# Value steps in two pieces, and new order tables, in a causal attention kernel

## The edit

A value step is issued as pieces: a full or first diagonal step (FULL, D0) as two of 256 columns, D1 as the two parts that it had, D2 as one. Each piece has a place of its own. Places of units, turns and value pieces now count in eighths of a bank; those of one bank are issued in the order of their eighths. The tables are new: units move to earlier places, and value steps and saves move too. (288 eighths are the 36 banks of a quad; rows of UNIT and TURN count from the start of the quad before, rows of VALUE from that of the quad itself.)

```diff
+PIECES = {FULL: 2, D0: 2, D1: 2, D2: 1}
+PARTS_OF_BANK = 8
 UNIT_BANK = [
...
-    [4, 5, 7, 8, 9, 9, 12, 14, 15, 16, 18, 19, 21, 23, 25, 27, 28, 29, 30, 31, 32, 35],
-    [0, 2, 4, 5, 7, 9, 10, 12, 14, 16, 17, 18, 18, 20, 22, 23, 25, 26, 27, 28, 30, 31],
...
-    [-3, -1, 1, 3, 4, 7, 7, 10, 12, 14, 15, 17, 17, 21, 22, 24, 26, 28, 29, 32, 33, 35],
+    [16, 32, 41, 64, 72, 88, 96, 120, 128, 136, 137, 144, 168, 168, 168, 168, 170, 184, 193, 216, 225, 240],
+    [-32, -23, -16, -7, 1, 24, 33, 56, 57, 64, 73, 88, 97, 112, 121, 136, 152, 161, 176, 184, 192, 208],
...
+    [-47, -32, -23, 0, 9, 32, 41, 57, 64, 80, 89, 104, 113, 121, 136, 137, 160, 169, 184, 193, 209, 225],
 ]
 TURN_BANK = [
...
-    [23, 39],
+    [57, 264],
 ]
 VALUE_BANK = [
...
-    [16, 19, 23, 27, 32, 36, 38, 39, 42, 44],
-    [12, 15, 17, 21, 24, 27, 30, 38, 38, 38],
+    [(112, 120), (136, 160), (168,), (192, 208), (224, 240), (248, 256), (264, 272), (288, 296), (312, 328), (328,)],
+    [(64, 64), (96, 112), (120,), (144, 144), (160, 168), (192, 200), (216, 232), (264, 272), (280, 280), (280,)],
 ]
 SAVE_BANK = [
...
-    [24, 44],
-    [18, 45],
+    [21, 41],
+    [15, 45],
 ]
-SPLIT_BANK = [[-3, 2], [-25, -5], [-17, -6], [-8, -8], [-25, -25], [-21, -21], [-12, -12], [-31, -6]]
+SPLIT_BANK = [[-3, 1], [-25, -5], [-33, -9], [-34, -9], [-33, -7], [-32, -6], [-31, -7], [-32, -7]]
...
-            def values(i, s):
+            def values(i, s, c):
...
                 if kind in (FULL, D0):
-                    pieces = [(kb, 0, HALF, 0)]
+                    b, q0, q1, pitch, at = kb, 256 * c, 256 * c + 256, HALF, 256 * c
...
+                for j in range(QUAD):
+                    src = ring[:, s % P_RING, j * pitch + at:j * pitch + at + q1 - q0]
+                    mm = pe.matmul(psV[32 * j:32 * j + 32, q0:q1], va[:, b, j, :], src,
+                                   start=(s == FIRST[i][hf] and c == 0), stop=(s == LAST[i][hf] and c == PIECES[kind] - 1))
+                if c == PIECES[kind] - 1:
+                    mm.then_inc(pv_done, 1)
...
             def beside(n):
+                for at in range(PARTS_OF_BANK * n, PARTS_OF_BANK * (n + 1)):
...
+                            for c in range(PIECES[STEPS[i][s][0]]):
+                                if VALUE_AT[i][s][c] == at:
+                                    values(i, s, c)
```

More of the change, by code:

```diff
@@ L70, with place @@
 AHEAD = None
+PARTS_OF_BANK = 8
 UNIT_BANK = [
-    [AHEAD, AHEAD, AHEAD, AHEAD, AHEAD, AHEAD, AHEAD, AHEAD, AHEAD, AHEAD, AHEAD, AHEAD, AHEAD, AHEAD, AHEAD, AHEAD, AHEAD, AHEAD, AHEAD, AHEAD, AHEAD, 38],
[7 rows of a table removed]
+    [AHEAD, AHEAD, AHEAD, AHEAD, AHEAD, AHEAD, AHEAD, AHEAD, AHEAD, AHEAD, AHEAD, AHEAD, AHEAD, AHEAD, AHEAD, AHEAD, AHEAD, AHEAD, AHEAD, AHEAD, AHEAD, 288],
[7 rows of a table added]
 ]
 TURN_BANK = [
[L82 to L88, removed]
-    [23, 39],
+    [AHEAD, 328],
+    [169, 281],
+    [57, 233],
+    [57, 257],
+    [56, 273],
+    [57, 272],
+    [64, 256],
+    [57, 264],
 ]
 VALUE_BANK = [
[8 rows of a table removed]
[8 rows of a table added]
 ]
 SAVE_BANK = [
-    [24, 50],
-    [22, 44],
-    [18, 45],
-    [18, 45],
-    [19, 47],
-    [20, 49],
-    [24, 44],
-    [18, 45],
+    [24, 43],
+    [20, 46],
+    [21, 46],
+    [22, 46],
+    [21, 45],
+    [21, 47],
+    [21, 41],
+    [15, 45],
 ]
-SPLIT_BANK = [[-3, 2], [-25, -5], [-17, -6], [-8, -8], [-25, -25], [-21, -21], [-12, -12], [-31, -6]]
+SPLIT_BANK = [[-3, 1], [-25, -5], [-33, -9], [-34, -9], [-33, -7], [-32, -6], [-31, -7], [-32, -7]]
 LATE_SPLIT = [[-2, 10, 27], [-2, 19, 28], [-2, 29, 50], [19, 59, 59]]
 LATE_BANK = [[6, 30], [9, 30], [32, 54], [55, 62]]
-def place(i, bank):
-    return -1 if bank is AHEAD else NBANKS * i + bank
+def place(i, at):
+    return -1 if at is AHEAD else PARTS_OF_BANK * NBANKS * i + at
 UNIT_AT = [[place(i - 1, b) for b in UNIT_BANK[i]] for i in range(QUADS)]
 TURN_AT = [[place(i - 1, b) for b in TURN_BANK[i]] for i in range(QUADS)]
-VALUE_AT = [[place(i, b) for b in VALUE_BANK[i]] for i in range(QUADS)]
-SAVE_AT = [[place(i, b) for b in SAVE_BANK[i]] for i in range(QUADS)]
-RING_TURNS = sorted(n for row in TURN_AT for n in row if n >= 0)
+VALUE_AT = [[[place(i, b) for b in step] for step in VALUE_BANK[i]] for i in range(QUADS)]
+SAVE_AT = [[NBANKS * i + b for b in SAVE_BANK[i]] for i in range(QUADS)]
+TURN_BEHIND = [[-1 if at < 0 else at // PARTS_OF_BANK for at in row] for row in TURN_AT]
+RING_TURNS = sorted(n for row in TURN_BEHIND for n in row if n >= 0)
 def ring_place(i, n):
@@ L133, in turn_place @@
 def turn_place(i, hf):
-    at = TURN_AT[i][hf]
+    at = TURN_BEHIND[i][hf]
     return at + 1 + RING_TURNS.index(at)
@@ L751, in beside @@
                     for hf in ORDER[i]:
-                        if TURN_AT[i][hf] == n:
+                        if TURN_BEHIND[i][hf] == n:
                             save_maxima(i, hf)
@@ L1028, in shifted @@
                 mm.then_inc(b_filled, 1)
-            def values(i, s):
+            def values(i, s, c):
                 kind, hf, kb = STEPS[i][s]
-                if kind == FULL:
+                if c == 0 and kind == FULL:
                     pe.wait_ge(exp_done, ring_place(i, BANK_END[i][s] - 1) + 1)
-                else:
+                elif c == 0:
                     pe.wait_ge(masked, i * NMASKS + MASK_END[i][s])
-                if s == FIRST[i][hf]:
+                if c == 0 and s == FIRST[i][hf]:
@@ L1038, in values @@
                     wait(pe, ot_saved, 2 * i + ORDER[i].index(hf))
-                if s == 0:
+                if c == 0 and s == 0:
                     pe.wait_ge(va_ready, 2 * i + 1)
-                if kind == D0 and hf == 1:
+                if c == 0 and kind == D0 and hf == 1:
                     pe.wait_ge(va_ready, 2 * i + 2)
                 if kind in (FULL, D0):
-                    pieces = [(kb, 0, HALF, 0)]
+                    b, q0, q1, pitch, at = kb, 256 * c, 256 * c + 256, HALF, 256 * c
@@ L1045, in values @@
                 elif kind == D1:
-                    pieces = [(4 * hf + 1, P, HALF, 0), (4 * hf + 3, 3 * P, HALF, 3 * P)]
+                    b, q0, q1, pitch, at = ((4 * hf + 1, P, HALF, HALF, 0), (4 * hf + 3, 3 * P, HALF, HALF, 3 * P))[c]
                 else:
[L1048 to L1053, removed]
@@ L1054, in values @@
-                mm.then_inc(pv_done, 1)
-            def beside(n):
[L1057 to L1068, removed]
+                    b, q0, q1, pitch, at = 4 * hf + 2, 2 * P, HALF, 256, 0
@@ new lines, in values @@
+                for j in range(QUAD):
[4 more added lines that the diff above has]
+                    mm.then_inc(pv_done, 1)
+            def beside(n):
+                for at in range(PARTS_OF_BANK * n, PARTS_OF_BANK * (n + 1)):
+                    for i in range(QUADS):
+                        for u in range(NUNITS):
+                            if UNIT_AT[i][u] == at:
+                                scores(i, u)
+                    for i in range(QUADS):
+                        for hf in ORDER[i]:
+                            if TURN_AT[i][hf] == at:
+                                turn_in_ring(i, hf)
+                    for i in range(QUADS):
+                        for s in range(NSTEPS):
+                            for c in range(PIECES[STEPS[i][s][0]]):
+                                if VALUE_AT[i][s][c] == at:
+                                    values(i, s, c)
```

## The program it belongs to

```python
x  = L0_attn_x                       # (2, 1024, 128) float32
xn = layernorm(x)                    # over the last axis, eps 1e-5
Q, K, V = heads(xn @ wq.T), heads(xn @ wk.T), heads(xn @ wv.T)   # 16 heads of 8
Q, K = rope(Q), rope(K)
scores = where(causal, Q @ K.T / sqrt(8), -inf)
out  = softmax(scores) @ V
ffn  = (xn @ CB.T) * (SCB / 127) + bias
y    = x + out @ wo.T + ffn
```

## Where the time went without the edit

| what | us |
|---|---|
| median of 3 runs | 247.66 |
| lowest and highest | 246.38, 249.35 |
| the profiled execution, its own time | 246.22 |
| its span in the profile | 244.4 |
| TensorE busy in the span | 229.0 |
| VectorE busy | 215.5 |
| ScalarE busy | 186.2 |
| GpSimd busy | 105.1 |

### One profiled run, no edit

One profiled execution on the slowest core, in us unless ns is written; L12 is line 12 of the kernel. 1 busy time (PEld: TensorE's weight loads), 2 busy tenths in 40 slices (PEclk: granted clock), 3 DMA queues, 4 the chain that ended last, 5 costly groups with the idle time before them and its releaser, 6 DMA issues.

```text
span 244.4 us, 10075 instructions
## 1 busy us (share of the span) xinstructions
PE 229.0 (94%) x4278; PEld 132.6 (54%) x4278; DVE 215.5 (88%) x590; ACT 186.2 (76%) x368; POOL 105.1 (43%) x169
## 2 busy tenths in 40 slices
PE   6788698989999999999999999999999999999983
PEld 6355353245356665555557556655675556565352
DVE  6998589999999999999998999899999998996064
ACT  2176712379989896889879888998898899989951
POOL 5488829619457485492323043105400540162030
PEclk9999999999999999999999999999999999999999
DMA  6835567200212723450045004500740130010523
GB/s 181 259 115 183 194 178 205 56 4 7 68 46 82 223 72 111 139 152 4 4 151 137 4 3 135 156 3 17 238 123 4 45 92 3 5 44 7 146 72 89
DMA packets 15877, 22.94 MB, mean 94 GB/s; under 512 B 1988, under 2 KB 10564, under 8 KB 15832
## 3 DMA queue, kind: packets, MB, share of 16 engines
q1 hardware_dynamic: 15764, 22.29, 30.3%
q10 hardware_dynamic: 68, 0.02, 0.0%
HBM read 13.70 MB, written 8.39 MB: 90 GB/s over the span
## 4 chain that ended last, share of the span: by engine, by line
PE 70%; DVE 19%; ACT 4%; issue 3%; POOL 2%; POOLq 0%; DVEq 0%; ACTq 0%
PE psV L1052 22%; PE psA L970 21%; PE psB L978 20%; DVE prod L851 14%; ACT ring L732 2%; PE psA L924 2%; PE psA L1094 1%; PE psB L957 1%; PE psB L952 1%; DVE prod L813 1%; ACT ot L667 1%; DVE rot L820 1%; POOL rstd L491 1%; DVE stats L777 1%; POOL ring L576 1%
## 5 line engine op out<-in xcount | busy, mean ns | idle before, releaser
L851 DVE CUSTOM_DVE_ANT_0 prod<-psA,cmask 128x128 f32<-128x128 f32 (+7 forms) x256 | 177.5, 754 | 12.1 <-PE psA L970 10.5
L732 ACT ACTIVATE ring<-psB 128x512 f32<-128x512 f32 x288 | 153.4, 605 | 20.6 <-PE psB L978 18.3
L978 PE MATMUL psB<-qs,ks 128*32 128x512 bf16 (+15 forms) x1536 | 105.2, 313 | 0.2
L970 PE MATMUL psA<-ks,qs 128*32 128x512 bf16 (+12 forms) x1536 | 95.5, 314 | 3.6 <-DVE mx L851 2.7
L1052 PE MATMUL psV<-ring,va 128*32 128x512 f32 (+3 forms) x768 | 79.6, 487 | 0.3 <-POOL ring L576 0.3
L978 PEld LDWEIGHTS psB<-qs,ks 128*32 128x32 bf16 x1536 | 49.5, 96 | 40.6 <-ACT ring L732 19.2
L576 POOL TENSOR_SCALAR_AFFINE_SELECT ring<-ring 128x512 f32<-128x512 f32 x64 | 39.3, 635 | 42.0 <-ACT ring L732 41.9
L970 PEld LDWEIGHTS psA<-ks,qs 128*32 128x32 bf16 x1536 | 37.8, 95 | 35.1 <-DVE mx L851 23.4
L1052 PEld LDWEIGHTS psV<-ring,va 128*32 128x32 f32 x768 | 26.8, 109 | 11.5 <-issue 4.5
L556 POOL CAST shifts<-mx 128x16 bf16<-128x16 f32 x16 | 3.1, 196 | 65.1 <-DVE mx L851 65.1
L851 DVE DVE_READ_ACCUMULATOR2_ANT mx<- 128x1 f32 x256 | 21.3, 83 | 0.0
(11 more groups left out here) (98 smaller groups left out, 154.0 us busy)
## 6 DMA issues: line engine op xcount, KB each, us to landing
qs<-q_scratch SPq DMA_DIRECT2D x16, 288.0 KB
ks<-k_scratch SPq DMA_DIRECT2D x16, 288.0 KB
o_scratch<-ot SPq DMA_DIRECT2D x12, 256.0 KB, 2.2
q_scratch<-ot SPq DMA_DIRECT2D x20, 128.0 KB, 2.4
k_scratch<-ot SPq DMA_DIRECT2D x12, 128.0 KB, 2.1
x_sb<-x SPq DMA_DIRECT2D x4, 256.0 KB, 4.2
rope_sb<-rope SPq DMA_DIRECT2D x2, 512.0 KB, 6.6
rot<-o_scratch SPq DMA_DIRECT2D x3, 256.0 KB, 4.7
```

Of the source, the lines that this page charges most:

```text
L732: act.activation(ring[:, s % P_RING, k * HALF:(k + 1) * HALF], bank_b(e % B_RING), ACT.Exp)\
L851: last = dve.tensor_tensor_reduce(masked_scores[:, u % 2, at:at + w], psA[:, (u % 2) * SEQ + at:(u % 2) * SEQ + at + w], cmask[:, SEQ - w: ...
L970: mm = pe.matmul(psum[strip:strip + STRIP, at:at + n], queries[:, strip:strip + STRIP], keys[:, 0:n], start=True, stop=True)
L978: mm = pe.matmul(psum[strip:strip + STRIP, at + n:at + size], keys[:, strip:strip + STRIP], queries[:, n:size], start=True, stop=True)
```

## Forecast, written ahead of the run

Three engines share one in-order pipeline, with VectorE starving late behind TensorE's queue. Of its idle time 4 to 5 us go, perhaps a third returns as ScalarE waits: 247.7 - 2.9 = 244.8 us, range 241.3 to 248.8.

## On the chip

Run time went up by 1.3%.

| what | before | after |
|---|---|---|
| median, us | 247.02 (4 runs) | 250.14 (4 runs) |
| lowest and highest, us | 246.28, 249.35 | 249.49, 251.15 |
| ratio of the two, with its 95% interval | | 1.0127 [1.0074, 1.018] |
| the profiled execution: its own time, its span, us | 246.22, 244.4 | 249.49, 247.8 |

The kernel became slower by about 3 us. The page after has, in its first part, the busy time of each engine, and in its list of costliest groups the lines that answer to the earlier trace rows (the maxima are now line 854, the exponentials 735, the psA scores 973, the value steps 1054).

The account below looks back on a forecast made before the run.

Parts of the forecast that it names:

- two pieces cost what one step costs: Value steps on TensorE: 0.43 us per 256-column piece against 0.86 per 512-column step, despite twice the weight loads.
- VectorE starves late and the change feeds it: Late in the kernel: VectorE, busy 22.95 of 25 us, waits behind TensorE's queue; shorter value blocks and earlier units cut this.
- the forecast net of 2.9: Whole kernel: 4 to 5 us of VectorE idle time saved, perhaps a third returning as ScalarE waits.
- The step that failed: VectorE's waits for psA: halved value blocks and earlier units both attack 10.5 us; roughly half, 4 to 5 us, goes.
- The rival to the other side: Units too early for VectorE stop TensorE at psA; 2.7 us wait grows to 6, about 251 us; slower by over 1%: 0.17.
- The output tail keeps its order and its time: End of the kernel: the output tail was claimed unchanged in order and time.

## Looking back

### Why the prediction was wrong

The prediction was 244.8 us, a gain of 2.9, in a range of 241.3 to 248.8; measured was a loss, 247.02 to 250.14 us, ratio 1.0127 [1.0074, 1.018].

**The main cause.** The new tables place most units of row maxima earlier, by up to eight banks, also where VectorE has no idle time. Between 55 and 105 us of the kernel before, VectorE was busy for 49.06 of 50 us. Quad 2's first maximum started at 73.98 us before and at 74.06 after, although 14 of the 22 units ahead of it stood earlier, by up to 6.75 banks. What the earlier places changed was the rest: TensorE works through one list, stood at each unit until VectorE had emptied one of the two places in psA, and the scores for ScalarE stood behind it. By 74 us 32 exponentials had started in place of 37; exponential 60 was 5.9 us late, and only 4.0 us of that was made good later. With the old tables and the steps cut in two the kernel took 246.1 us. The unit places of one quad, quad 1, set there as the change has them and nothing else, cost 4.3 us (250.42); with its turns and quad 0's value steps and saves moved too, 5.6 us. A stretch is one quad's exponentials beside the next quad's maxima; the changed kernel with its first two, up to about 100 us, put back took 247.08 us, ratio 1.0007 [0.9977, 1.0036].

**That two pieces cost what one step costs: right.** The old tables with the steps cut in two gave 0.9968 [0.9929, 1.0008]. Weight loads were busy for 148.6 us in place of 132.6, and none of it is seen in the time. By the Trainium skill (TensorE: Matmul & The Clock Gate, "Step-by-step: what each phase is for") weight loads are pulled ahead of matmuls in flight while matmuls keep their order; both agree with these runs, the first with the 0.9968, the second with the scores stuck behind a unit. The Trainium skill (Perfetto Trace Analysis, "Identifying the Most-Contended Engine") judges how close TensorE is to its limit by the share of peak arithmetic reached and by the busy share of weight loads, not by that of matmuls. As to matmuls the traces agree: 25.00 of 25 us busy between 130 and 155 us in both kernels, while the exponentials between 105 and 155 us rose from 78 to 83. As to weight loads the measurement differs and decides: they were busy for 54% of the span and then for 61%, with the same columns in the same time.

**That VectorE starves late and the change feeds it: right for VectorE, but only about half of its idle time was late, and feeding it did not shorten the kernel.** Of the 10.5 us for which VectorE waited for TensorE to fill psA, 5.6 lay behind 105 us, 0.5 between 55 and 105, and 4.3 before 55. The change cut the late part to 2.0. VectorE's busy time between 180 and 205 us went from 22.95 to 24.51 us of 25, and exponentials 60 to 240 took 114.0 us in place of 117.1. That this is close to the forecast net of 2.9 says little: in each run with such a gain 2.3 us or more had been lost ahead of it. With the first two stretches put back the late wait fell to 2.5 us and VectorE started its last maximum 3.8 us earlier (counted from the first exponential), yet the kernel took as long as before. The cut alone, with both pieces back to back, left the wait at 10.4 us and the 117 us as they were (117.2); the new tables with whole steps, each at the place of its last piece, took 263.53 us, which doesn't tell the cut from the later place of the first half.

**The step that failed** is that the cut and the forward move both attack the 10.5 us of VectorE's idle time, of which half was to go, with a net gain of 2.9 us. It took the total for late idle time, let the forward move (put at two to five banks, in quad 2 four to eight) act only there, and put no price on it where VectorE is full. In its place the runs showed that the idle time fell by 3.6 us behind 105 us and rose by 3.2 between 55 and 105, in total from 10.5 to 9.8, and that the exponentials lost 5.9 us by 95 us. The row for the early stretch (24.43 us of 25) stood in the prediction's own text, and an earlier place can't give more than the 0.57 us in 25 that it leaves idle. The Trainium skill (Perfetto Trace Analysis, "Optimization Strategy") says that the most-contended engine can change over a kernel; this trace agrees, with VectorE busy for 24.63 of 25 us between 55 and 80 us and 22.95 between 180 and 205.

**The rival to the other side was named and had the right cause**, and nearly the right time: 251 us for units placed earlier than VectorE can drain psA. The time was luck. It looked for the price in TensorE's direct wait for the maxima, 2.7 us growing to 6. That wait grew to 3.6 only. The price was in what stood behind: ScalarE's idle time, and two stops of TensorE, 2.4 us in all, at turns whose shifts GpSimd split late, after other work of its list that had waited for the late ScalarE. How much of the loss those two stops make was not measured by itself; the unit places of quad 1 alone, with the old turns, cost 4.3 us.

**"The output tail keeps its order and its time": half right.** From the last exponential's start to the end of the span it is 10.3 us before and 10.5 after. Ahead of that, the last quad's exponentials, 252 to 287, took 21.0 us in place of 19.8, in the changed kernel and in the one with two stretches put back alike. What causes that is not known.

**What stays open** is what holds the exponentials back late in the kernel once VectorE is fed, and whether a lead of the units can be built without loss. The loss was paid in the first stretch by the change, in the second when the first alone was put back (249.89 us), and with 2.3 us at 90 to 110 us when two stretches were put back; always where VectorE had little idle time. Building it later was not tried.

### What to carry to other kernels

Before work is moved forward in an in-order list, read the engine that consumes it stretch by stretch: where that engine is already full (24.6 of 25 us here), an earlier place doesn't make the work earlier, it makes everything behind it later. The price isn't seen in the wait at the moved work (0.3 us at a time here); count what came through behind it by a fixed time, such as 32 exponentials in place of 37 by 74 us. Nor does a fed engine mean a shorter kernel: here VectorE's last maximum came 1.4 us earlier and the last exponential 3.1 us later. And an order table that pays off in steady state can be lost in the ramp that leads to it, so test the two apart.

### What the runs showed of the hardware

- Weight loads of 128 rows by 32 columns took 106 to 113 ns each in float32, yet 384 more of them cost no time: those of the value steps were busy for 41.8 us in place of 26.8, at a ratio of 0.9968.
- In one profiled execution the clock granted to TensorE was 0.50 between 9.3 and 12.6 us, the lower of its two levels (1.2 of 2.4 GHz), and 1.00 between 5.8 and 9.2 us and from 12.7 on; TensorE had been busy for 2.01 of the 3.40 us ahead of the fall. Six float32 matmul records of 512 columns that began at 8.93 us took 4.51 us, where in the kernel before, at 1.00, they took 2.81, and the first exponential was 1.5 us late.
